# A graph attention layer on 8 cores: the first row half three blocks ahead, and products of tiles 0 to 3 between the second halves

## The chip, the cores and the metric

The kernel runs on all 8 NeuronCores of one Trainium2 chip. Each core computes 1024 of the 8192 output rows from the whole of x and its own 1024 rows of the adjacency matrix. There is no exchange between cores. The metric is the device time in microseconds of the slowest core. Three timed runs of the kernel before gave a median of 225.43 us (225.22 to 225.91).

## The reference

One graph attention layer with a residual and a layer norm, N = 8192 nodes and 256 features, all float32:

```python
h = x @ W.T
src = h @ a1
dst = h @ a2
e = jax.nn.leaky_relu(src[:, None] + dst[None, :], negative_slope=0.2)
e = jnp.where(adj == 0, jnp.float32(-9e15), e)
attention = jax.nn.softmax(e, axis=1)
x = _layernorm(x + attention @ h, axis=-1)      # eps 1e-5, no affine part
```

The matrix `adj` holds 0 and 1, about two ones in a thousand, with the diagonal set.

## The kernel before

The neighbours (8192) are cut into 64 blocks of 128, and a core's 1024 rows lie along the free axis in two halves of 512. The exponential of the leaky ReLU is written as a maximum of two products, so that one VectorE instruction makes the unnormalised weights of a block (`w`, L573, 128 neighbours x 1024 rows) and another adds them to the row sums (`sum_ps`, L607). TensorE multiplies the weights with x and sums in PSUM (`acc`, two halves of two banks each), over all 64 blocks. Only then is the sum multiplied with W ("products", L800), eight tiles of 128 rows, and each tile is divided by its row sum, added to x and normalised.

Two kinds of block feed TensorE. Whole blocks (13 of 64, all at or before block 55) are multiplied in float32 (L766). The others are parted: ScalarE rounds `w` to `w_hi` (L497), GpSimd makes the rest `w_lo = w - w_hi` (L416), and TensorE makes three passes (L752): w_hi with x_hi, w_hi with x_lo, and last w_lo with x_hi. A pass has 2 matmuls of 512 columns for each half of the rows. The third pass waits on `lo_ready`, which GpSimd raises. The last eight blocks, 56 to 63, are all parted. GpSimd makes the rests in block order, and a ring of four slots holds `w`, `w_hi` and `w_lo`.

The engines run in parallel, each through its own instructions in the order in which they are written; semaphores join them. At the end the order of TensorE is given by `pe_round` and the constant `TAIL` (before: 1). The blocks up to 64 - TAIL take both halves of the rows. Then come the first halves of the last TAIL blocks, which raise `half_done`, eight small matmuls that turn the row sums (L816), and the second halves, each of which raises `block_done`. Then come the eight products, tile by tile (tiles 0 to 3 lie in the first half of the rows and 4 to 7 in the second), with a small matmul that counts unsafe values (L827) between tile 3 and tile 4.

What follows a product:

- ScalarE copies the finished half of `acc` from PSUM to `y` (L515, one copy for each half), and a product waits for the copy of its half (`y_ready`). `y` uses two slots of `w`.
- Tiles 0, 2 and 4: ScalarE scales the product by one over the row sum ("divide", L534), and GpSimd adds the result to the rows of x in `res` (L425).
- Tiles 1, 3, 5, 6 and 7: VectorE does both in one instruction ("residual", L652).
- Tiles are normalised in four groups of two, g = 0 to 3. VectorE takes the statistics of both tiles (L680) and joins them (L683). ScalarE takes the square root of the variance ("std", L522), and VectorE makes the reciprocal (L637) and the offset (L639). ScalarE then normalises the group's two tiles (L540), and SyncE writes them out. For g = 3 VectorE does the last step itself (L643).

A bank of a product is used again: tile t + 4 takes the bank of tile t, and TensorE waits until that one has been read (`wait_product_used`). The queues of ScalarE and VectorE in this part are written out by hand in the loops that the change edits.

Of the kernel before, what the change touches and what calls it, by code (L numbers as in the profile page):

```python
# [46 lines left out]
TILES = ROWS // P  # L47
HALVES = 2
BANK = ROWS // HALVES
HALF_TILES = TILES // HALVES  # L50
BLOCKS = N // P
# [34 lines left out]
X_SLOTS = 2  # L86
POOL_DST = (1,)
VEC_DST = tuple(m for m in range(BATCHES) if m not in POOL_DST)
TAIL = 1
NORM_ENDS = [2, 4, 6, 8]  # L90
NORMS = len(NORM_ENDS)
ACT_TILES = (0, 2, 4)
# [12 lines left out]
def gat_kernel(nc, x_quads, adj, x_rows, x_rows_t, W_a, W_t, out):  # L105
# [3 lines left out]
    with ExitStack() as ctx:  # L109
# [40 lines left out]
        acc = ctx.enter_context(nc.psum_tensor("acc", [P, HALVES, FK, BANK], F32))  # L150
# [15 lines left out]
        w_t_loaded = sem("w_t_loaded")  # L166
# [317 lines left out]
        def act_round(act, r):  # L484
            if r == 1:
                act_scale_x(act, 1, 0)
                act_x_hi(act, 1, 0)
                act_scale_x(act, 1, 1)
            for b in range(BLOCKS):
                if r == 1:  # L490
                    act.wait_ge(arg_ready, b + 1)
                    nc.scalar.activation(w[:, b % RING, :], w[:, b % RING, :], ACT.Exp).then_inc(exp_ready, 1)
                if b not in WHOLE:
                    act.wait_ge(w_ready, r * BLOCKS + b + 1)
                    if made_before(r, b, RING) > 0:
                        act.wait_ge(block_done, made_before(r, b, RING))
                    nc.scalar.copy(w_hi[:, b % RING, :], w[:, b % RING, :]).then_inc(hi_ready, 1)  # L497

                if b in SCALE_AT:
                    act_scale_x(act, r, SCALE_AT[b])  # L500
                if b in X_HI_AT:
                    act_x_hi(act, r, X_HI_AT[b])
                if r == 0:
                    for m, part in DOTS_AT.get(b, ()):
                        act_dst(act, m, part)

            act.wait_ge(summed, (r + 1) * BLOCKS)
            nc.scalar.copy(row_sum_parts[:, :], sum_ps[:, :]).then_inc(sums_copied, 1)
            nc.scalar.preload_act_table(ACT.Sqrt)
            for h in range(HALVES):  # L510
                if h == 0:
                    act.wait_ge(half_done, r + 1)
                else:
                    act.wait_ge(block_done, (r + 1) * BLOCKS)
                nc.scalar.copy(y[:, h, :, :], acc[:, h, :, :]).then_inc(y_ready, 1)  # L515
            act.wait_ge(row_sum_ready, r + 1)
            act_divide(act, r, 0)
            act_divide(act, r, 1)
            for g in range(NORMS):
                act.wait_ge(var_ready, r * NORMS + g + 1)  # L520
                part = norm_tiles(g)
                nc.scalar.activation(std[:, 0, part], mean_var[:, part, 1], ACT.Sqrt,  # L522
                                     bias=eps[:, 0:1]).then_inc(std_ready, 1)
                if g + 2 < NORMS:
                    act_divide(act, r, g + 2)
                if g + 1 < NORMS:
                    act_normalise(act, r, g)

        def act_divide(act, r, g):

# [124 lines left out]
        def vec_epilogue(dve, r, norm):  # L655
# [17 lines left out]
            for g in range(NORMS):  # L673
                tiles = range(TILES)[norm_tiles(g)]
                for t in tiles:
                    if t in ACT_TILES:
                        dve.wait_ge(res_pool, r * len(ACT_TILES) + ACT_TILES.index(t) + 1)
                    else:
                        wait_product_used(dve, r, t)
                    last = nc.vector.bn_stats(bn[:, t, :], res[:, t, :])  # L680
                norm(last)
                for t in tiles:
                    last = nc.vector.bn_aggr(mean_var[:, t, :], bn[:, t, :])  # L683
                last.then_inc(var_ready, 1)

                if g + 1 < NORMS:
                    vec_residual(dve, r, g + 1)
                vec_finish(dve, r, g, norm)
                if r == 0 and g == 0:
                    dve.wait_ge(worst_counted, 1)  # L690
                    nc.vector.tensor_scalar(unsafe[:, :], count[:, 0:1], 0.0, None, ALU.is_gt).then_inc(flag_ready, 1)
# [93 lines left out]
                last = pe_pass(b, h, x_hi, w_lo, final=True)  # L785
            return last

        def pe_products(pe, r, h):

            pe.wait_ge(y_ready, r * HALVES + h + 1)  # L790
            for t in range(h * HALF_TILES, (h + 1) * HALF_TILES):
                if h >= 1:
                    wait_product_used(pe, r, t - HALF_TILES)
                elif t == 1 and r == 0:
# [9 lines left out]
        def pe_round(pe, r):  # L804
# [10 lines left out]
            for t in range(TILES):  # L815
                last = nc.tensor.matmul(turned_sums[:, t, :], row_sum_parts[:, t * P:(t + 1) * P],  # L816
                                        ones[:, 0:2], start=True, stop=True)
            last.then_inc(sums_turned, 1)
            for b in range(BLOCKS - TAIL, BLOCKS):
                pe_block(pe, r, b, (1,)).then_inc(block_done, 1)  # L820
            if r == 0:
                pe.wait_ge(w_t_loaded, 16)
            pe_products(pe, r, 0)
            if r == 0:

                pe.wait_ge(worst_ready, 1)
                nc.tensor.matmul(count, ones[:, :], found[:, 4:5].to_broadcast([P, 2]),  # L827
                                 start=True, stop=True).then_inc(worst_counted, 1)
            pe_products(pe, r, 1)

        @block.tensor
        def _(pe):
# [57 lines left out]
```

## Time and profile before

| | before |
|---|---|
| median of 3 timed runs | 225.43 us |
| time of the profiled execution | 225.25 us |
| its span, slowest core | 223.4 us (the cores: 222.3 to 223.4) |
| TensorE busy | 210.4 us, 94% |
| VectorE busy | 189.8 us, 85% |
| GpSimd busy | 147.9 us, 66% |
| ScalarE busy | 131.9 us, 59% |
| mean granted TensorE clock of the cores | 0.977 to 0.987 |

The span runs from the first to the last instruction or transfer in the profile; the execution's own time is 1.85 us longer. PE is TensorE, PEld its weight loads, DVE VectorE, ACT ScalarE, POOL GpSimd, SPq the queue of SyncE. Times in a row are in us from the start of the span. Instructions of an engine overlap a little in their records: the next one may start before the last one's duration is over. Nearly all of the span is the loop over the blocks; the part that the change touches is the last 25 us.

### The profile page before, as it was taken

Reading aid. Unit: us, or ns where it says so; the run is one execution under the profiler, and the core shown is the slowest. Engines: PE = TensorE matmul, PEld = TensorE weight load, DVE = VectorE, ACT = ScalarE, POOL = GpSimd, SP = SyncE. Lnnn points to the kernel's source line nnn. Section 1 sums busy time; section 2 is a strip of 40 time slices with the busy share of each in tenths; the row PEclk is TensorE's granted clock in tenths of the full one; section 3 lists DMA queues with packets and bytes.
Section 4 is the critical chain, followed back from the end, with each engine's and each line's share of the span. In section 5 each row is a group of like instructions: output and inputs, shape, how many; then the busy total and the mean of one; then the engine's idle time right before and its main releaser. Section 6 shows DMA issues by size and latency. Waiting matters only on the chain.

```text
span 223.4 us, 2661 instructions; the slowest of 8 cores (222.3 to 223.4 us)
## 1 busy us (share of the span) xinstructions
PE 210.4 (94%) x780; PEld 146.2 (65%) x780; DVE 189.8 (85%) x195; ACT 131.9 (59%) x307; POOL 147.9 (66%) x72
## 2 busy tenths in 40 slices
PE   8899998999999999999999999999999999999940
PEld 7335365575857577676868585858585858888830
DVE  0167999999999898989898999989898999990581
ACT  2163748785953866666666666566666766451370
POOL 0034366977776788786969595959596999991210
PEclk9999999999999999999999999999999999999995
DMA  5999999999999999565656996647474610000033
GB/s 117 260 355 330 347 320 334 341 328 309 326 296 290 238 286 279 181 199 175 199 167 205 290 270 177 240 125 224 139 230 144 209 74 0 0 3 0 0 101 100
DMA packets 14789, 45.86 MB, mean 205 GB/s; under 512 B 1328, under 2 KB 3888, under 8 KB 14768
## 3 DMA queue, kind: packets, MB, share of 16 engines
q1 hardware_dynamic: 14768, 45.62, 65.4%
q14 instruction: 13, 0.11, 0.2%
q8 instruction: 8, 0.13, 0.2%
HBM read 44.57 MB, written 1.05 MB: 204 GB/s over the span
## 4 chain that ended last, share of the span: by engine, by line
PE 62%; DVE 11%; issue 9%; DMA 7%; SPq 4%; POOL 4%; ACT 1%; DVEq 0%; ACTq 0%; POOLq 0%
PE acc L752 43%; PE acc L766 15%; DMA adj_sb<-adj 7%; DVE sum_ps L607 5%; DVE x_work L298 4%; POOL w_lo L416 2%; SPq L346 2%; POOL x_lo L305 2%; SPq L354 1%; PE sum_ps L800 1%; ACT res L540 1%; PE row_ps L800 1%; PE sum_ps L816 1%; SPq L372 1%; DVE res L652 0%
## 5 line engine op out<-in xcount | busy, mean ns | idle before, releaser
L416 POOL TENSOR_TENSOR w_lo<-w,w_hi 128x1024 fp32r<-128x1024 f32 x48 | 114.7, 2403 | 35.3 <-ACT w_hi L497 25.7
L497 ACT CAST w_hi<-w 128x1024 fp32r<-128x1024 f32 x48 | 50.4, 1051 | 58.3 <-DVE w L573 58.1
L573 DVE SCALAR_TENSOR_TENSOR w<-row_ps,node_q,adj_sb 128x1024 f32<-128x1024 f32 x63 | 80.4, 1276 | 1.4 <-DMA adj_sb<-adj 1.4
L607 DVE SCALAR_TENSOR_TENSOR sum_ps<-w,node_v,sum_ps 128x1024 f32<-128x1024 f32 x63 | 80.5, 1278 | 0.2
L766 PE MATMUL acc<-w,x_whole 128*128 128x512 f32 x128 | 57.7, 593 | 0.7 <-DVE w L583 0.3
L752 PE MATMUL acc<-w_hi,x_hi 128*128 128x512 f32 x192 | 57.4, 420 | 0.0
L752 PE MATMUL acc<-w_lo,x_hi 128*128 128x512 f32 x192 | 52.8, 396 | 2.3 <-POOL w_lo L416 2.3
L752 PE MATMUL acc<-w_hi,x_lo 128*128 128x512 f32 x192 | 51.5, 389 | 0.0
L752 PEld LDWEIGHTS acc<-w_hi,x_hi 128*128 128x128 f32 x192 | 35.7, 188 | 14.2 <-issue 7.7
L752 PEld LDWEIGHTS acc<-w_lo,x_hi 128*128 128x128 f32 x192 | 35.3, 188 | 13.1 <-POOL w_lo L416 6.2
L766 PEld LDWEIGHTS acc<-w,x_whole 128*128 128x128 f32 x128 | 24.1, 189 | 26.4 <-issue 23.2
L752 PEld LDWEIGHTS acc<-w_hi,x_lo 128*128 128x128 f32 x192 | 36.0, 188 | 7.7
L305 POOL TENSOR_TENSOR x_lo<-x_work,x_hi 128x768 fp32r<-128x768 f32 (+2 forms) x16 | 30.3, 1894 | 7.4 <-ACT x_hi L482 7.4
L453 ACT ACTIVATE x_work<-x_work 128x256 f32<-128x256 f32 x64 | 26.0, 407 | 10.7 <-DVE x_work L298 10.0
L298 DVE TENSOR_TENSOR x_work<-x_sb,dst_vec 128x1024 f32<-128x1024 f32 (+1 forms) x16 | 24.1, 1506 | 8.4 <-POOL x_lo L305 6.5
L475 ACT ACTIVATE x_work<-x_sb,node_v 128x256 f32<-128x256 f32 x47 | 20.3, 496 | 0.1
L482 ACT CAST x_hi<-x_work 128x768 fp32r<-128x768 f32 (+2 forms) x16 | 13.3, 832 | 0.2
L453 ACT ACTIVATION_READ_ACCUMULATOR x_work<-x_work 128x1 f32 x64 | 12.0, 187 | 0.0
L298 POOL TENSOR_TENSOR x_work<-x_sb,dst_vec 128x512 f32<-128x512 f32 x1 | 1.3, 1266 | 13.6 <-DMA x_sb<-x_quads 13.6
L425 POOL TENSOR_TENSOR res<-res,divided 128x256 f32<-128x256 f32 x3 | 2.2, 727 | 9.4 <-ACT divided L534 9.4
L745 PE MATMUL row_ps<-rows_t,src_vec 128*128 128x512 f32 x8 | 5.9, 910 | 0.6 <-DMA rows_t<-x_rows_t 0.6
L475 ACT ACTIVATE x_whole<-x_sb,node_v 128x256 f32<-128x256 f32 x13 | 6.4, 493 | 0.0
(55 smaller groups left out, 70.6 us busy)
## 6 DMA issues: line engine op xcount, KB each, us to landing
adj_sb<-adj SPq DMA_DIRECT2D x64, 512.0 KB, 5.0
x_sb<-x_quads SPq DMA_DIRECT2D x7, 1024.0 KB, 14.3
rows_t<-x_rows_t SPq DMA_DIRECT2D x2, 512.0 KB, 7.7
res<-x_rows SPq DMA_DIRECT2D x1, 1024.0 KB, 8.5
out<-res SPq DMA_DIRECT2D x4, 256.0 KB, 3.2
x_sb<-x_quads SPq DMA_DIRECT2D x2, 256.0 KB, 8.9
x_sb<-x_quads SPq DMA_DIRECT2D x1, 512.0 KB, 10.3
w_a<-W_a SPq DMA_DIRECT2D x1, 258.0 KB, 2.7
```

The source lines that it names most:

```text
L298: ops.tensor_tensor(work(m), x_blocks(m), dst_vec[:, :].unsqueeze(1).broadcast_to([P, len(batch(m)), F]), ALU.mult).then_inc(made, 1)
L305: nc.gpsimd.tensor_tensor(x_place(x_lo, m), part_work(m), x_place(x_hi, m).bitcast(F32), ALU.subtract).then_inc(x_lo_ready, 1)
L416: nc.gpsimd.tensor_tensor(w_lo[:, b % RING, :], w[:, b % RING, :], w_hi[:, b % RING, :].bitcast(F32), ALU.subtract).then_inc(lo_ready, 1)
L453: last = nc.scalar.activation(work(m)[:, k, :], work(m)[:, k, :], ACT.Copy, accum_out=dst[:, b:b + 1])
L475: last = nc.scalar.activation(to, x_sb[:, b, :], ACT.Copy, scale=node_v[:, b:b + 1])
L482: nc.scalar.copy(x_place(x_hi, m), part_work(m)).then_inc(x_hi_ready, 1)
L497: nc.scalar.copy(w_hi[:, b % RING, :], w[:, b % RING, :]).then_inc(hi_ready, 1)
L573: nc.vector.scalar_tensor_tensor(w[:, b % RING, :], row_ps[:, :], node_q[:, b:b + 1], adj_block(b).bitcast(U32), ALU.max, ALU.min).then_in ...
L607: made = nc.vector.scalar_tensor_tensor(sum_ps[:, :], w[:, b % RING, :], v, sum_ps[:, :], ALU.mult, ALU.add)
L745: last = nc.tensor.matmul(row_ps[:, at], src_vec[:, k, 0:1].to_broadcast([P, P]), rows_t[:, k, at], start=(k == 0), stop=(k == FK - 1))
L752: last = nc.tensor.matmul(acc[:, h, f, :], x_part[:, b % X_RING, f * P:(f + 1) * P], w_part[:, b % RING, h * BANK:(h + 1) * BANK], start=F ...
L766: last = nc.tensor.matmul(acc[:, h, f, :], x_whole[:, WHOLE.index(b) % WHOLE_SLOTS, f * P:(f + 1) * P], w[:, b % RING, h * BANK:(h + 1) * ...
```

## The change

The first halves of the last three blocks (61, 62, 63) now run ahead of their second halves (TAIL 1 to 3). The products of tiles 0 and 1 are issued behind the second half of block 61, and those of tiles 2 and 3 behind the second half of block 63. Before, all products stood behind the second half of block 63, so tiles 2 and 3 stand where they stood. The wait for the transfer of W goes to before the second halves. ScalarE's copy of the second half of `acc` moves from behind the first copy to behind the normalisation of group 0, and the divides of tiles 2 and 4 stand later. VectorE's residual of tile 3 goes behind reciprocal and offset of group 0.

```diff
-TAIL = 1
+TAIL = 3
...
-            for h in range(HALVES):
-                if h == 0:
-                    act.wait_ge(half_done, r + 1)
-                else:
-                    act.wait_ge(block_done, (r + 1) * BLOCKS)
-                nc.scalar.copy(y[:, h, :, :], acc[:, h, :, :]).then_inc(y_ready, 1)
+            act.wait_ge(half_done, r + 1)
+            nc.scalar.copy(y[:, 0, :, :], acc[:, 0, :, :]).then_inc(y_ready, 1)
             act.wait_ge(row_sum_ready, r + 1)
             act_divide(act, r, 0)
-            act_divide(act, r, 1)
             for g in range(NORMS):
                 act.wait_ge(var_ready, r * NORMS + g + 1)
                 part = norm_tiles(g)
                 nc.scalar.activation(std[:, 0, part], mean_var[:, part, 1], ACT.Sqrt,
                                      bias=eps[:, 0:1]).then_inc(std_ready, 1)
-                if g + 2 < NORMS:
-                    act_divide(act, r, g + 2)
+                if 1 <= g and g + 1 < NORMS:
+                    act_divide(act, r, g + 1)
                 if g + 1 < NORMS:
                     act_normalise(act, r, g)
+                if g == 0:
+
+                    act.wait_ge(block_done, (r + 1) * BLOCKS)
+                    nc.scalar.copy(y[:, 1, :, :], acc[:, 1, :, :]).then_inc(y_ready, 1)
+                    act_divide(act, r, 1)
...
-                if g + 1 < NORMS:
+                if 1 <= g and g + 1 < NORMS:
                     vec_residual(dve, r, g + 1)
                 vec_finish(dve, r, g, norm)
+                if g == 0:
+                    vec_residual(dve, r, 1)
...
-        def pe_products(pe, r, h):
-
+        def pe_products(pe, r, tiles):
+
+            h = tiles[0] // HALF_TILES
             pe.wait_ge(y_ready, r * HALVES + h + 1)
-            for t in range(h * HALF_TILES, (h + 1) * HALF_TILES):
+            for t in tiles:
...
+            if r == 0:
+                pe.wait_ge(w_t_loaded, 16)
             for b in range(BLOCKS - TAIL, BLOCKS):
                 pe_block(pe, r, b, (1,)).then_inc(block_done, 1)
-            if r == 0:
-                pe.wait_ge(w_t_loaded, 16)
-            pe_products(pe, r, 0)
+                if b == BLOCKS - TAIL:
+                    pe_products(pe, r, range(0, 2))
+            pe_products(pe, r, range(2, HALF_TILES))
...
-            pe_products(pe, r, 1)
+            pe_products(pe, r, range(HALF_TILES, TILES))
```

TensorE's instructions in a row, before, from the last pass of block 62 on; `row_sum_parts` is a copy of the row sums, and `w` as the input of a product is `y`:

```order
L752 MATMUL acc<-w_lo,x_hi 128x512 x4
L752 MATMUL acc<-w_hi,x_hi 128x512 x2
L752 MATMUL acc<-w_hi,x_lo 128x512 x2
L752 MATMUL acc<-w_lo,x_hi 128x512 x2
L816 MATMUL sum_ps<-ones,row_sum_parts 128x2 x8
L752 MATMUL acc<-w_hi,x_hi 128x512 x2
L752 MATMUL acc<-w_hi,x_lo 128x512 x2
L752 MATMUL acc<-w_lo,x_hi 128x512 x2
L800 MATMUL sum_ps<-w_t,w 128x256 x2
L800 MATMUL row_ps<-w_t,w 128x256 x4
L800 MATMUL sum_ps<-w_t,w 128x256 x2
```

The first row is of both halves, the next three are the first half of block 63. Now, from the last pass of the first half of block 62 on:

```order
L754 MATMUL acc<-w_lo,x_hi 128x512 x2
L754 MATMUL acc<-w_hi,x_hi 128x512 x2
L754 MATMUL acc<-w_hi,x_lo 128x512 x2
L754 MATMUL acc<-w_lo,x_hi 128x512 x2
L819 MATMUL sum_ps<-ones,row_sum_parts 128x2 x8
L754 MATMUL acc<-w_hi,x_hi 128x512 x2
L754 MATMUL acc<-w_hi,x_lo 128x512 x2
L754 MATMUL acc<-w_lo,x_hi 128x512 x2
L803 MATMUL sum_ps<-w_t,w 128x256 x2
L803 MATMUL row_ps<-w_t,w 128x256 x2
L754 MATMUL acc<-w_hi,x_hi 128x512 x2
```

Counted from the start of block 61, the third pass of block 63 now has 16 matmuls ahead of it (6 for each first half of 61 and 62, and 4 of its own), where it had 28 (12, 12 and 4); the turned sums and the products of tiles 0 and 1 come earlier too, and two second halves stand between the products of tile 1 and tile 2.

ScalarE's instructions in a row, before, from the copies of `acc` (`w<-acc`, which is `y`) on; the divides are of tiles 0, 2 and 4, by the bank that they read:

```order
L515 COPY w<-acc 128x1024 x2
L534 ACTIVATE divided<-sum_ps,row_sum 128x256
L534 ACTIVATE divided<-row_ps,row_sum 128x256
L522 ACTIVATE std<-mean_var,eps 128x2
L534 ACTIVATE divided<-sum_ps,row_sum 128x256
L540 ACTIVATE res<-res,offset,std 128x256 x2
L522 ACTIVATE std<-mean_var,eps 128x2
L540 ACTIVATE res<-res,offset,std 128x256 x2
```

And now:

```order
L511 COPY w<-acc 128x1024
L534 ACTIVATE divided<-sum_ps,row_sum 128x256
L517 ACTIVATE std<-mean_var,eps 128x2
L540 ACTIVATE res<-res,offset,std 128x256 x2
L526 COPY w<-acc 128x1024
L534 ACTIVATE divided<-row_ps,row_sum 128x256
L517 ACTIVATE std<-mean_var,eps 128x2
L534 ACTIVATE divided<-sum_ps,row_sum 128x256
L540 ACTIVATE res<-res,offset,std 128x256 x2
```

The second copy and the divide of tile 2 now stand behind std and normalisation of group 0, and the divide of tile 4 stands behind the std of group 1 instead of behind that of group 0.

## Rows read from the trace of the kernel before

**Rows 1.** Page, parts 2 and 4: granted clock in 40 slices; shares of the chain.
```profile
PEclk9999999999999999999999999999999999999995
PE 62%; DVE 11%; issue 9%; DMA 7%; SPq 4%; POOL 4%; ACT 1%; DVEq 0%; ACTq 0%; POOLq 0%
```
**Rows 2.** Timeline, TensorE, blocks 62 and 63: start, duration, engine, line, what, count.
```profile
200.54 1.07 PE L752 MATMUL acc<-w_hi,x_hi 128*128 128x512 f32 x4
...
203.26 0.62 PE L752 MATMUL acc<-w_hi,x_hi 128*128 128x512 f32 x2
...
204.62 1.84 PE L816 MATMUL sum_ps<-ones,row_sum_parts 128*128 128x2 f32 x16
```
**Rows 3.** Timeline, GpSimd, the rests of blocks 59 to 63.
```profile
190.34 11.88 POOL L416 TENSOR_TENSOR w_lo<-w,w_hi 128x1024 fp32r<-128x1024 f32 x5
```
**Rows 4.** Waits of TensorE (total, times, longest); timeline of one such wait.
```profile
PE acc L752 <- POOL w_lo L416: 2.3, 7, 0.6
...
28.57 2.40 POOL L416 TENSOR_TENSOR w_lo<-w,w_hi 128x1024 fp32r<-128x1024 f32 x1 [0.66 <-ACT w_hi L497]
...
31.02 1.20 PE L752 MATMUL acc<-w_lo,x_hi 128*128 128x512 f32 x4 [0.31 <-POOL w_lo L416]
...
32.05 1.07 PE L752 MATMUL acc<-w_hi,x_hi 128*128 128x512 f32 x4
```
**Rows 5.** Timeline, TensorE, second half of block 63 and the products.
```profile
206.32 0.71 PE L752 MATMUL acc<-w_hi,x_hi 128*128 128x512 f32 x2
...
207.78 1.02 PE L800 MATMUL sum_ps<-w_t,w 128*128 128x256 f32 x4
...
208.64 1.89 PE L800 MATMUL row_ps<-w_t,w 128*128 128x256 f32 x8
...
210.36 1.03 PE L800 MATMUL sum_ps<-w_t,w 128*128 128x256 f32 x4
...
211.37 1.11 PE L800 MATMUL sum_ps<-w_t,w 128*128 128x256 f32 x4
...
214.04 1.03 PE L800 MATMUL sum_ps<-w_t,w 128*128 128x256 f32 x4
```
**Rows 6.** Timeline, ScalarE, VectorE and GpSimd behind the products.
```profile
207.97 1.01 ACT L515 COPY w<-acc 128x1024 f32<-128x1024 f32 x1 [2.14 <-PE acc L752]
...
208.90 0.47 ACT L534 ACTIVATE divided<-sum_ps,row_sum 128x256 f32<-128x256 f32 x1
209.51 0.73 POOL L425 TENSOR_TENSOR res<-res,divided 128x256 f32<-128x256 f32 x1 [7.29 <-ACT divided L534]
209.77 0.48 DVE L652 SCALAR_TENSOR_TENSOR res<-row_ps,row_sum,res 128x256 f32<-128x256 f32 x1 [2.03 <-PE row_ps L800]
...
210.28 0.75 DVE L680 BATCH_NORM_STATS2 bn<-res 128x6 f32<-128x256 f32 x2
...
211.07 0.25 DVE L683 BATCH_NORM_AGGREGATE mean_var<-bn 128x2 f32<-128x6 f32 x2
...
211.35 0.29 ACT L522 ACTIVATE std<-mean_var,eps 128x2 f32<-128x2 f32 x1 [0.31 <-DVE mean_var L683]
...
212.89 1.08 ACT L540 ACTIVATE res<-res,offset,std 128x256 f32<-128x256 f32 x2
...
213.87 0.29 ACT L522 ACTIVATE std<-mean_var,eps 128x2 f32<-128x2 f32 x1
...
214.19 0.17 DVE L637 RECIPROCAL std<-std 128x2 f32<-128x2 f32 x1 [0.33 <-ACT std L522]
...
214.47 0.74 DVE L680 BATCH_NORM_STATS2 bn<-res 128x6 f32<-128x256 f32 x2
214.58 1.09 ACT L540 ACTIVATE res<-res,offset,std 128x256 f32<-128x256 f32 x2 [0.43 <-DVE offset L639]
...
215.78 0.48 DVE L652 SCALAR_TENSOR_TENSOR res<-sum_ps,row_sum,res 128x256 f32<-128x256 f32 x1
...
218.07 0.73 DVE L643 TENSOR_SCALAR res<-res,mean_var,std 128x256 f32<-128x256 f32 x2
```

## The prediction, made before the changed kernel was run

> **What bounds the kernel now.** I read the page's chain first, then the timeline of the last 25 us engine by engine. The chain is TensorE's for 62% of the span, and the granted clock is full in every slice but the last, in which TensorE has nothing left to do [rows 1]. So up to the products the matmul stream sets the time, and the change leaves its amount alone. What it can alter is idle time inside the stream, and the way from the products to the last write. The reader should see two things there.
>
> First, a block costs TensorE 203.26 - 200.54 = 2.72 us, half a block 204.62 - 203.26 = 1.36 us, half of a pass 0.455 us [rows 2]. GpSimd makes the rests of blocks 59 to 63 in one piece without a gap, and the last is done at 190.34 + 11.88 = 202.22 [rows 3]. TensorE wants it at 203.26 + 4 x 0.227 = 204.17: the slack is 1.95 us.
>
> Second, behind the products stands a chain that is as long as the products themselves: divide, GpSimd's addition, statistics, std, reciprocal, offset, normalisation [rows 6]. The last product ends at 214.04 + 1.03 = 215.07 [rows 5], the last VectorE instruction at 218.07 + 0.73 = 218.80, and the execution takes 225.25, 6.45 us more, which stays as it is.
>
> **The change part by part.**
>
> *First halves ahead.* Block 61 began at 200.54 - 2.72 = 197.82, both before and after the change. Three first halves put the third pass of block 63 at 197.82 + 2 x 1.36 + 0.91 = 201.45, where it stood at 204.17. GpSimd is done at 202.22 and nothing in the change makes it earlier: its 11.88 us of work begin long before. (Block 62 wants its rest at 200.09 and has it at about 202.22 - 2.37 = 199.85, so it doesn't wait.) What such a wait costs is seen earlier in the trace [rows 4]: GpSimd ended at 28.57 + 2.40 = 30.97, TensorE went on at 31.02, 0.05 later, and the next pass came 1.03 us after that, where four matmuls otherwise take 0.91, so 0.12 more. The turned sums then begin at 202.22 + 0.05 + 0.12 + 0.455 = 202.85, against 201.91 without a wait: **TensorE loses 0.94 us**. Against before (204.62) they are 1.77 us earlier.
>
> The bounds of that term: 0.8 (no restart cost) and 1.1 (the restart costs as much again).
>
> For the clock, rows 4 show seven waits of this kind (the longest 0.6 us of TensorE idle), and rows 1 show the clock full through all of them. The Trainium skill (TensorE: Matmul & The Clock Gate, "What's actually happening") says that the gate's default state is the throttled one, and that an idle TensorE falls back to 1.2 GHz. If one wait of 0.9 us did that, the 13 us of TensorE work behind it would run slower, and the time could go up by several us; by the rows it doesn't, and I give this 1 in 100.
>
> *Products of tiles 0 and 1 early.* The second half of block 61 begins at 206.32 - 1.77 = 204.55 and product 0 at 207.78 - 1.77 = 206.01 [rows 5]. The copy of the first half is long done: it begins at about 203.06 and takes 1.01 us [rows 6]. The wait for W costs nothing, since its transfer goes out with the load of block 44. Product 1 begins at 206.01 + 0.86 = 206.87. Two half blocks follow, 207.73 to 210.45, then product 2. From product 2 (208.64 + 0.86 = 209.50 before) on, TensorE's stream is the old one, 0.95 us later: tile 4 could begin at 211.37 + 0.95 = 212.32, and the last product ends at 216.02.
>
> *The chain behind them, in ScalarE's new order*, each step by the distance between the same two instructions in rows 6:
> - Product 0 ends at 206.01 + 1.02 = 207.03; divide of tile 0 from 207.06 to 207.53; GpSimd 0.14 later, 207.67 to 208.40.
> - Residual of tile 1: before it began 1.13 after its product did (209.77 - 208.64), so 206.87 + 1.13 = 208.00. Statistics of group 0: + 0.51 = 208.51. Join: + 0.79 = 209.30. std: + 0.28 = 209.58.
> - Reciprocal: + 0.32 = 209.90 (VectorE is free now, since tile 3 has been moved behind it). Normalisation, with the offset between: + 0.39 (214.58 - 214.19) = 210.29.
> - **Only now the copy of the second half**, + 0.98 = 211.27 to 212.28. The last block was done at about 210.6, so the copy waits some 0.6 us for ScalarE's queue. Tile 4 could begin at 212.32: TensorE just doesn't wait, or waits 0.1 us.
> - **Divide of tile 2 behind it**: + 0.93 = 212.20 to 212.67. GpSimd 212.81 to 213.54, statistics of group 1 at 213.58 (GpSimd's end + 0.04, as at 210.28 before).
> - Join + 0.79 = 214.37, std of group 1 + 0.28 = 214.65 to 214.94. **The divide of tile 4 is queued behind this std**. Its product has been ready since about 212.32 + 1.11 = 213.43, and ScalarE has stood still since 212.67, as it waits for the statistics of group 1. Divide at about 214.85 (queued instructions overlap by 0.1) to 215.32, GpSimd 215.46 to 216.19, statistics of group 2 at 216.23.
>
> Before, the statistics of group 2 began at 214.47 [rows 6]. So this point is **1.76 us later**. From there the order is the old one in all engines (residuals of tiles 6 and 7, reciprocal, offset, group 3), and tiles 6 and 7, whose products are done at 216.02 at the latest, are wanted after 217. The whole remainder moves by 1.76.
>
> *The first copy* no longer has the second one behind it, and *tile 3's residual* runs in VectorE's idle time before 213.58: no cost. The early write of group 0 is not the last one, so it gives nothing. The count of unsafe values stands at about 212.2 and releases nobody on this path.
>
> **Sum:** 225.25 + 1.76 = 227.01 for an execution like the profiled one. The median of the three runs is 0.18 above it, which gives 227.19; I put 227.1. Of the 1.76, TensorE's wait makes 0.94, and ScalarE's order the other 0.82. Without either, the earlier start of tiles 0 and 1 would still give nothing at the end, as the last tiles need the last products.
>
> The other terms have small unknowns: three places where an overlap is assumed (0.1 each), the copy's wait, and whether block 63 is followed by a matmul that starts slowly, as at 206.32 (0.71 for 2, against 0.62 at 203.26). Together plus or minus 0.4. The likeliest case's own range is 226.4 to 227.7.
>
> **The rivals.**
>
> 1. *TensorE's stream sets the end.* If the chain behind product 0 were shorter than I make it, only TensorE's 0.95 us would count: last product at 216.02, its residual at 216.04, against an old start of 215.78 [rows 6], so + 0.3 (0.26) and 225.6. For it: the products end only 3.7 us before the last instruction, and 94% of the span is TensorE. The Trainium skill (Perfetto Trace Analysis, "Optimization Strategies") says that the aim is to keep the matmul engine as busy as possible, and by that rule alone the price of this change would be the idle time that it adds. Against it: the gap on ScalarE between 212.67 and 214.65 and the divide of tile 4 behind it follow from the queue, not from a duration. 9 in 100.
>
> 2. *No wait for block 63's rest, ScalarE's order as forecast.* 227.1 - 0.94 = 226.2. For it: spans of GpSimd are rough. Against it: rows 4 have TensorE starting 0.05 us behind the end of such a span, so the ends are good, and the five rests run without a gap. 9 in 100.
>
> 3. *Faster: neither wait is there.* Then TensorE ends at 215.07 as before, and VectorE, which before took tile 7 only at 215.78 because of the queue ahead of it, takes it at 215.1: - 0.7, so 224.7. Its place is the residual of tile 7; it decides if GpSimd ends block 63 before 201.4 and the statistics of group 2 start before 214. Rows 3 and the sum above speak against both. 4 in 100.
>
> 4. *A longer wait at the copy.* If the copy of the second half ends more than 0.1 us later than 212.28 (a later product 0, a slower normalisation), TensorE stands still before tile 4, and tiles 5 to 7 with it. A further 0.5 to 1.5 us, so 227.6 to 228.6. 5 in 100.
>
> **How the numbers follow.** Forecast 72, rivals 9, 9, 4 and 5, the clock 1. A measurement of this kernel can tell about 0.3%, 0.68 us, from no change. Slower by more than that (over 226.1): forecast 72, rival 4 and the clock 6, half of rival 2, 5 of 9, makes 83. Within: rival 1 and the rest of rival 2, 13. Faster: 4. The range from 226.0 to 228.0 leaves out rivals 1 and 3 (13), a part of rival 2 (2 to 3) and of rival 4 and the clock (3).
>
> **What would show each step right or wrong** in the profile of the changed kernel:
> - TensorE idle before the third pass of block 63, released by GpSimd's w_lo, the turned sums 0.94 us after the point at which they would follow without a gap. If there is no such gap, rival 2 or 3.
> - The copy of the second half beginning right behind the normalisation of group 0, and not released by TensorE.
> - ScalarE idle for about 2 us before the std of group 1, released by VectorE's statistics, and the divide of tile 4 directly behind that std. GpSimd's third addition about 2 us after the product of tile 4.
> - From the start of the statistics of group 2 to the last VectorE instruction the same 4.33 us as before (218.80 - 214.47). If the end moves by less than these statistics do, the chain that I take for the critical one isn't.
> - The forecast is wrong if the last product releases a residual directly (rival 1), or if the granted clock falls before the products are done.

## The result, and the profile after

The changed kernel is slower: median 227.98 us (227.48 to 229.15, 4 runs) against 225.47 us for the kernel before (4 runs), ratio 1.010 with a 95% interval of 1.007 to 1.013. The forecast was slower, 227.1 us, in a range of 226.0 to 228.0.

| | before | after |
|---|---|---|
| time of the profiled execution | 225.25 us | 227.48 us |
| its span, slowest core | 223.4 us | 225.7 us |
| spans of the cores | 222.3 to 223.4 | 223.6 to 225.7 |
| TensorE busy | 210.4 us | 211.3 us |
| TensorE waiting for GpSimd's rests (L754, L752 before) | 2.3 us | 2.8 us |

The other engines' busy times did not move: VectorE 189.8, ScalarE 131.9 and GpSimd 147.9 us in both. The last row but one of the table already points at a surprise, since the change adds no matmul: TensorE is busy 0.9 us longer. The cores also lie twice as far apart as before. So two profiles of the changed kernel have to be read, that of a typical core and that of the slowest one.

The first is core 4, span 224.4 us. On it GpSimd ends the last rest at 190.36 + 11.87 = 202.23, where core 3 of the kernel before had it at 202.22 [rows 3], so that its times can be laid beside the old ones without a shift. Timeline (start, duration, engine, line, what, count, idle time before with its releaser):

```profile
190.36 11.87 POOL L416 TENSOR_TENSOR w_lo<-w,w_hi 128x1024 fp32r<-128x1024 f32 x5
...
202.28 0.73 PE L754 MATMUL acc<-w_lo,x_hi 128*128 128x512 f32 x2 [0.58 <-POOL w_lo L416]
...
202.85 1.84 PE L819 MATMUL sum_ps<-ones,row_sum_parts 128*128 128x2 f32 x16
...
206.03 1.03 PE L803 MATMUL sum_ps<-w_t,w 128*128 128x256 f32 x4
...
208.54 0.75 DVE L680 BATCH_NORM_STATS2 bn<-res 128x6 f32<-128x256 f32 x2
...
210.34 1.09 ACT L540 ACTIVATE res<-res,offset,std 128x256 f32<-128x256 f32 x2 [0.43 <-DVE offset L639]
...
211.33 0.99 ACT L526 COPY w<-acc 128x1024 f32<-128x1024 f32 x1
...
212.38 1.13 PE L803 MATMUL sum_ps<-w_t,w 128*128 128x256 f32 x4
...
213.53 0.75 DVE L680 BATCH_NORM_STATS2 bn<-res 128x6 f32<-128x256 f32 x2 [0.56 <-POOL res L425]
...
214.60 0.30 ACT L517 ACTIVATE std<-mean_var,eps 128x2 f32<-128x2 f32 x1 [1.90 <-DVE mean_var L683]
214.80 0.45 ACT L534 ACTIVATE divided<-sum_ps,row_sum 128x256 f32<-128x256 f32 x1
...
215.07 1.03 PE L803 MATMUL sum_ps<-w_t,w 128*128 128x256 f32 x4
...
215.33 0.73 POOL L425 TENSOR_TENSOR res<-res,divided 128x256 f32<-128x256 f32 x1 [1.84 <-ACT divided L534]
216.09 0.75 DVE L680 BATCH_NORM_STATS2 bn<-res 128x6 f32<-128x256 f32 x2 [0.81 <-POOL res L425]
...
219.70 0.73 DVE L643 TENSOR_SCALAR res<-res,mean_var,std 128x256 f32<-128x256 f32 x2
```

The reader is to see the two places of the forecast. The third pass of block 63 is released by GpSimd, and the turned sums follow at 202.85. ScalarE's second copy has no releaser beside it: it starts behind the normalisation, though block 63 was done at about 210.65, some 0.7 us earlier. ScalarE then stands still for 1.90 us until the std of group 1, and the divide of tile 4 comes only after it. The last VectorE instruction begins at 219.70, where it was 218.07 [rows 6]: **1.63 us later on a typical core**.

The second is core 2, the slowest, which sets the time. GpSimd was done there at 201.74, half a microsecond earlier than on core 4, and yet its span is 1.3 us longer. Its windows (stretch, length, TensorE's busy time and count of matmuls, granted clock, share of DMA, GB/s):

```profile
202.00:204.00 2.00, 2.00 (x18) 1.00 0.00 0
204.00:206.00 2.00, 2.00 (x7) 0.54 0.00 0
206.00:208.00 2.00, 2.00 (x8) 0.60 0.00 0
208.00:210.00 2.00, 2.00 (x10) 1.00 0.00 0
```

And a piece of its timeline:

```profile
204.06 1.10 PE L754 MATMUL acc<-w_hi,x_hi 128*128 128x512 f32 x2
204.96 1.05 PE L754 MATMUL acc<-w_hi,x_lo 128*128 128x512 f32 x2
205.81 1.05 PE L754 MATMUL acc<-w_lo,x_hi 128*128 128x512 f32 x2
206.66 1.48 PE L803 MATMUL sum_ps<-w_t,w 128*128 128x256 f32 x4
```

The granted clock falls to half (1.2 instead of 2.4 GHz) right behind the turned sums and stays there for most of 204 to 208. Passes that start 0.45 us apart at full clock start 0.85 to 0.90 apart, and two matmuls have a record of 1.05 us instead of 0.62 [rows 2, 5]. From the end of GpSimd's last rest to the last VectorE instruction it is 19.06 us on this core and 17.44 to 17.49 on the other seven (15.84 to 15.99 in the kernel before): **the spell costs the slowest core 1.6 us**. "Spell" stands below for such a stretch of half clock before the products end.

The kernel before had a fall of its own, of another size. Rows 1 are of core 3, whose clock stayed full; core 2 kept it too. On the other six cores the granted clock was 0.81 from 210 to 212 us on until TensorE was done. Core 4, windows in the same columns:

```profile
210.00:212.00 2.00, 2.00 (x12) 0.92 0.00 0
212.00:214.00 2.00, 2.00 (x9) 0.81 0.00 0
```

Their products end 13.43 to 13.56 us after GpSimd's last rest instead of 12.85, but the last VectorE instruction begins only 0.05 to 0.15 us later (15.90 to 15.99 against 15.84 and 15.85). So it hardly touches the comparison. No core of the changed kernel or of an experiment shows this level there, and what brings it stays open.

### The profile page after: what moved, and what is told of

The parts are those of the page before. It is cut to its first block and busy times, and to the rows that moved or that the text cites. A ratio compares the mean times of both kernels' runs of the same rounds, so it can differ in the third digit from the quotient of the medians.

```text
span 225.7 us, 2662 instructions; the slowest of 8 cores (223.6 to 225.7 us)
## 1 busy us (share of the span) xinstructions
PE 211.3 (94%) x780; PEld 146.8 (65%) x780; DVE 189.8 (84%) x195; ACT 131.9 (58%) x307; POOL 147.9 (66%) x72
## 3 DMA queue, kind: packets, MB, share of 16 engines
HBM read 44.57 MB, written 1.05 MB: 202 GB/s over the span
## 5 line engine op out<-in xcount | busy, mean ns | idle before, releaser
L754 PE MATMUL acc<-w_hi,x_hi 128*128 128x512 f32 x192 | 58.3, 423 | 0.0
L754 PE MATMUL acc<-w_lo,x_hi 128*128 128x512 f32 x192 | 53.7, 399 | 2.8 <-POOL w_lo L416 2.8
L754 PE MATMUL acc<-w_hi,x_lo 128*128 128x512 f32 x192 | 52.4, 392 | 0.0
L754 PEld LDWEIGHTS acc<-w_hi,x_hi 128*128 128x128 f32 x192 | 35.8, 189 | 14.2 <-issue 7.7
L754 PEld LDWEIGHTS acc<-w_lo,x_hi 128*128 128x128 f32 x192 | 35.5, 189 | 14.1 <-POOL w_lo L416 7.2
L754 PEld LDWEIGHTS acc<-w_hi,x_lo 128*128 128x128 f32 x192 | 36.3, 189 | 7.9
```

Of the source, the lines that this page charges most:

```text
L754: last = nc.tensor.matmul(acc[:, h, f, :], x_part[:, b % X_RING, f * P:(f + 1) * P], w_part[:, b % RING, h * BANK:(h + 1) * BANK], start=F ...
```

## The experiments

My theory had two parts by then. The first is the forecast's: TensorE's wait for GpSimd, and a chain of fixed length behind product 0 that goes through ScalarE's queue. The second was new: the wait, right ahead of the small matmuls of the turned sums, sometimes brings a spell of half clock. Each kernel was timed 6 to 13 times beside runs of the kernel before on the same chip (medians 225.79 us for e1 to e4, 225.88 for e5 to e8, 225.84 for e9 to e11), and its ratio is to those. "Median core" is the median over all cores and timed runs of a kernel, and "slowest above median" is how far the slowest core of a run stands above it, as a mean over the runs (for the kernel before 0.9 in the first and last group and 1.2 in that of e5 to e8). The traces are of one execution of each kernel. "Undisturbed" is a core without a spell.

**e1. The rest of block 63 in two halves.**

```diff
+                    if b == BLOCKS - 1:
+                        for h, made in enumerate((last_lo_half, lo_ready)):
+                            at = slice(h * BANK, (h + 1) * BANK)
+                            nc.gpsimd.tensor_tensor(w_lo[:, b % RING, at], w[:, b % RING, at],
+                                                    w_hi[:, b % RING, at].bitcast(F32), ALU.subtract).then_inc(made, 1)
...
+            if b == BLOCKS - 1 and tuple(halves) == (0,):
+                pe.wait_ge(last_lo_half, r + 1)
```

> The changed kernel, in which GpSimd makes the rest of block 63 in two halves of the rows and releases the first one by itself, so that TensorE's wait before the third pass of block 63 should go. Theory A (two costs that add: TensorE's wait, and the chain from product 0 through ScalarE's queue, plus a spell of half clock on some core, which comes out of that wait followed by the small matmuls of the turned sums): no wait, turned sums at 201.9 where they were at about 202.85, the last VectorE instruction 0.9 us earlier than on a core of the changed kernel without the spell (17.48 us after the end of GpSimd's last rest becomes about 16.5), no core at half clock between 200 and 212 us, 226.0 us (225.8 to 226.3). Rival B (the spell of half clock has nothing to do with the wait): the chain is 0.9 us shorter, but spells stay on one core in eight or so, and the median is 227.0 to 227.2. Rival C (ScalarE's queue alone sets the time): no gain, 227.9.

Measured: 226.6 us, ratio 1.0036 (1.0011 to 1.006). No wait, no spell, and the last VectorE instruction begins 16.33 to 16.48 us after GpSimd's last rest. That distance flatters the change a little, since GpSimd takes 11.99 to 12.02 us for the five rests now and 11.84 to 11.89 before. From the start of these five rests it is 28.35 to 28.49 us, and 29.30 to 29.36 on the undisturbed cores of the changed kernel: the wait was worth 0.93 us, as a mean over the cores. The median core is 0.5 us above that of the kernel before, where the changed kernel had 1.5. Theory A holds, though the median time is 0.3 above its range; the kernel before was 0.3 slower beside it, too. Timeline of core 4 of this kernel, TensorE without a gap up to the turned sums:

```profile
201.63 2.55 POOL L420 TENSOR_TENSOR w_lo<-w,w_hi 128x512 fp32r<-128x512 f32 x2
...
202.86 0.61 PE L761 MATMUL acc<-w_hi,x_lo 128*128 128x512 f32 x2
...
203.32 0.61 PE L761 MATMUL acc<-w_lo,x_hi 128*128 128x512 f32 x2
...
203.77 1.84 PE L829 MATMUL sum_ps<-ones,row_sum_parts 128*128 128x2 f32 x16
```

**e2. Two blocks ahead.**

```diff
-TAIL = 3
+TAIL = 2
```

> The changed kernel with two blocks ahead instead of three (TAIL = 2): block 63's third pass comes at 202.81, after GpSimd's 202.22, so there is no wait, but product 0 begins at about 206.42 instead of 206.01. Theory A: the last VectorE instruction begins 13.67 us after product 0, as on the undisturbed cores of the changed kernel, so it ends 0.4 us later than there, no spell of half clock, 227.3 us (227.0 to 227.6). Rival D (the price of the change is TensorE's idle time): 0.94 us less than an undisturbed core of the changed kernel, 226.0 us.

Measured: 227.45 us, ratio 1.0068 (1.0044 to 1.0091). The last VectorE instruction begins 13.66 to 13.68 us after product 0 on all eight cores, as it does on all seven undisturbed cores of the changed kernel. TensorE doesn't wait for GpSimd, and there is no spell. But another wait came, which I had not expected: on all eight cores TensorE is idle for 1.24 us ahead of tile 4, because the copy of the second half stands behind the normalisation in ScalarE's queue. Core 0:

```profile
210.73 1.09 ACT L540 ACTIVATE res<-res,offset,std 128x256 f32<-128x256 f32 x2 [0.43 <-DVE offset L639]
...
211.73 0.99 ACT L526 COPY w<-acc 128x1024 f32<-128x1024 f32 x1
...
212.77 1.13 PE L803 MATMUL sum_ps<-w_t,w 128*128 128x256 f32 x4 [1.24 <-ACT w L526]
```

So the 226.0 us of rival D are out, and GpSimd's rest is not the only cost. The kernel is not free of idle time on TensorE, though, and does not by itself tell that idle time from the chain; e6 does.

**e3. The orders of ScalarE and VectorE alone.**

```diff
-TAIL = 3
+TAIL = 1
```

> The changed kernel with TAIL = 1: TensorE's order is that of the kernel before, and the new orders of ScalarE and VectorE stand alone. Theory A: product 0 begins at 207.78 as before and the last VectorE instruction 13.67 us after it, at 221.45, 3.4 us later than before: 228.7 us (228.2 to 229.1). TensorE waits about 2.7 us for the copy of the second half. Rival D (only idle time that the first halves bring counts): 225.4 us.

Measured: 229.49 us, ratio 1.0158 (1.0126 to 1.019), 0.4 above the range of theory A. The median core is 3.5 us above that of the kernel before, as expected, and on the undisturbed cores the last VectorE instruction comes 13.65 to 13.66 us after product 0. But four of the eight cores had a spell of half clock, which I had not expected here. Core 0, timeline:

```profile
211.90 0.28 PE L832 MATMUL acc<-found,ones 128*128 128x2 f32 x2
...
213.73 0.99 ACT L526 COPY w<-acc 128x1024 f32<-128x1024 f32 x1
...
214.78 1.75 PE L803 MATMUL sum_ps<-w_t,w 128*128 128x256 f32 x4 [2.60 <-ACT w L526]
```

Its windows, in the same columns as above:

```profile
212.00:214.00 2.00, 0.18 (x3) 1.00 0.00 0
214.00:216.00 2.00, 1.22 (x4) 0.79 0.38 131
216.00:218.00 2.00, 2.00 (x6) 0.50 0.04 8
```

TensorE waits 2.60 us for the copy, and on these four cores the clock falls afterwards. So a long wait can bring a spell without the turned sums beside it (only the two records of L832 stand there). It costs less at this place: from product 0 to the last VectorE instruction it is 14.07 to 14.09 us, 0.4 more than without, though the products end 1.7 us later. The 1.24 us of e2 at the same place brought no spell on eight cores.

**e4. The turned sums behind the second half of block 61.**

```diff
-            pe.wait_ge(sums_copied, r + 1)
-            for t in range(TILES):
-                last = nc.tensor.matmul(turned_sums[:, t, :], ...)
-            last.then_inc(sums_turned, 1)
...
                 if b == BLOCKS - TAIL:
+                    pe.wait_ge(sums_copied, r + 1)
+                    for t in range(TILES):
+                        last = nc.tensor.matmul(turned_sums[:, t, :], ...)
+                    last.then_inc(sums_turned, 1)
```

> The changed kernel with the eight small matmuls of the turned sums behind the second half of block 61 instead of ahead of it. TensorE's wait for block 63's rest stays, as does the start of product 0 (206.0). Theory A1 (the spell of half clock needs the wait and the nearly empty small matmuls next to each other): no core at half clock between 200 and 212 us, 226.9 us (226.7 to 227.2), the cores' spans closer together. Rival A2 (the wait alone brings the spell): as the changed kernel, 227.9 us, with a spell on some cores.

Measured: 227.28 us, ratio 1.0059 (1.0036 to 1.0083), 0.08 above the range of theory A1. TensorE's wait is there on all cores (from GpSimd's end to the last VectorE instruction 17.44 to 17.48 us, as on the undisturbed cores of the changed kernel), no core has a spell, and the slowest core stands 0.9 us above the median core (1.7 in the changed kernel, 0.9 in the kernel before). Core 3, timeline:

```profile
202.79 0.72 PE L754 MATMUL acc<-w_lo,x_hi 128*128 128x512 f32 x2 [0.56 <-POOL w_lo L416]
...
203.35 0.63 PE L754 MATMUL acc<-w_hi,x_hi 128*128 128x512 f32 x2
...
204.75 1.84 PE L824 MATMUL sum_ps<-ones,row_sum_parts 128*128 128x2 f32 x16
```

Its windows:

```profile
202.00:204.00 2.00, 1.44 (x7) 1.00 0.03 8
204.00:206.00 2.00, 2.00 (x16) 1.00 0.00 0
```

The same wait and the same small matmuls, with 1.4 us more of dense work between them, leave the clock alone.

**e5. The changed kernel again**, beside the next three.

> The changed kernel once more, beside the others of this job. Theory A (a TensorE wait of 0.95 us right ahead of the turned sums now and then brings a spell of half clock on single cores): the median core is 1.5 us longer than the median core of the kernel before, the slowest core stands 1.3 to 1.7 us above the median core (0.9 in the kernel before and in the kernel with the sums later), and 227.6 to 228.1 us. Rival E (the spell of the first profile was chance): the slowest core stands 0.9 above the median core and the time is 227.2 to 227.4 us.

Measured: 228.88 us, ratio 1.0118 (1.0089 to 1.0147). Six of eight cores had a spell in the profiled execution, so that even the median core is 2.4 us longer than in the kernel before. That is above what theory A gave, and rival E is out: the spell is frequent. The two cores without one have 17.44 and 17.48 us, the six with one 18.98 to 19.10.

**e6. The divide of tile 4 ahead of the wait for group 1.**

```diff
             for g in range(NORMS):
+                if g == 1:
+                    act_divide(act, r, 2)
                 act.wait_ge(var_ready, r * NORMS + g + 1)
...
-                if 1 <= g and g + 1 < NORMS:
-                    act_divide(act, r, g + 1)
```

> The changed kernel with ScalarE's divide of tile 4 ahead of its wait for the statistics of group 1. Theory A (the queue of ScalarE is the second cost): the divide begins at the end of product 4, GpSimd's third addition 0.9 us after that, statistics of group 2 begin 0.9 us earlier, and the last VectorE instruction 12.8 us after product 0 instead of 13.67; median core 0.9 us below that of the changed kernel. Rival D (only TensorE's idle time counts): no change against the changed kernel.

Measured: 228.34 us, ratio 1.0118 (1.008 to 1.0155). The mechanism is as expected on every undisturbed core: 12.77 to 12.79 us from product 0 to the last VectorE instruction, where it was 13.67. The time shows little of it (e5: 228.88), because three of the eight cores had a spell (one span of 226.2 us, the other seven 223.1 to 225.1). Core 3, which had none:

```profile
213.66 0.75 DVE L680 BATCH_NORM_STATS2 bn<-res 128x6 f32<-128x256 f32 x2 [0.55 <-POOL res L425]
213.68 0.47 ACT L534 ACTIVATE divided<-sum_ps,row_sum 128x256 f32<-128x256 f32 x1 [0.85 <-PE sum_ps L803]
214.23 0.72 POOL L425 TENSOR_TENSOR res<-res,divided 128x256 f32<-128x256 f32 x1 [0.60 <-ACT divided L534]
...
215.34 0.74 DVE L680 BATCH_NORM_STATS2 bn<-res 128x6 f32<-128x256 f32 x2
```

The divide is released by the product now, and the statistics of group 2 begin 1.68 us after those of group 1, not 2.56 (216.09 - 213.53 on core 4 of the changed kernel). They no longer wait for GpSimd. This is the cleanest point against rival D: TensorE's wait is as long as before and its products end as late (13.84 to 13.89 us after GpSimd's last rest on the undisturbed cores of both kernels), and yet the last VectorE instruction begins 2.70 to 2.72 us after them instead of 3.59 to 3.61.

**e7. The copy of the second half and the divide of tile 2 first as well**: the block under `if g == 0:` stands ahead of `act_normalise` instead of behind it.

> As the last, and the copy of the second half and the divide of tile 2 stand ahead of the normalisation of group 0 as well. Theory A: the copy begins at the end of block 63, released by TensorE; statistics of group 1 0.6 us earlier than in the changed kernel, but those of group 2 only 1.0 us earlier in all (0.1 more than with tile 4's divide alone), since the product of tile 5 and GpSimd's third addition now bound them. Last VectorE instruction 12.7 us after product 0. If the gains simply add, it is 12.2.

Measured: 228.34 us, ratio 1.009 (1.0057 to 1.0122). The undisturbed cores have 12.61 to 12.64 us from product 0 on, 1.04 less than the changed kernel: the gains don't add. The median core is only 0.65 us above that of the kernel before, and the slowest stands 2.7 above the median: two cores had a spell, one of them a double one. The cores of the profiled execution:

```profile
core 2: 222.6 us, clock 0.986
core 3: 227.1 us, clock 0.981
core 4: 224.1 us, clock 0.993
core 5: 223.2 us, clock 0.994
...
core 7: 224.4 us, clock 0.985
```

Core 3 alone sets the time of this execution, 2.7 us above the next slowest core (224.4 us).

**e8 and e11. All of it: e7 with the rest of block 63 in two halves**, run twice.

> The last kernel together with the rest of block 63 in two halves, so that neither TensorE's wait nor ScalarE's queue is left. Theory A: TensorE ends its products as early as the kernel before did, the median core is 0.5 us below that of the kernel before (1.07 less than the last kernel), no spell of half clock in the last 25 us, and the ratio to the kernel before is 0.998 (0.996 to 1.0). If the end is bound by something that I have not seen, it is the kernel before's time or more.

> e8 once more, to narrow its interval. Theory A: ratio to the kernel before 0.998, no core at half clock in the last 25 us before the products end.

Measured: 225.33 us, ratio 0.9985 (0.9961 to 1.0009), and 225.37 us, ratio 0.9977 (0.9954 to 1.0). No wait, no spell on sixteen cores. The median core is 0.2 us below the kernel before in both. The 0.5 of the expectation was too much, as it took 1.07 us for the wait: with 0.93 the median core of e7, 0.65 above the kernel before, comes to 0.28 below it. From the start of the five rests to the last VectorE instruction it is 27.26 to 27.39 us on all sixteen cores, and 27.70 to 27.86 in the kernel before. The slowest of the eight cores had 223.5 us of span in both profiled executions. Core 4 of e8, whose products end at 214.29 + 1.03 = 215.32:

```profile
209.95 1.01 ACT L531 COPY w<-acc 128x1024 f32<-128x1024 f32 x1 [0.78 <-PE acc L761]
...
212.76 0.47 ACT L541 ACTIVATE divided<-sum_ps,row_sum 128x256 f32<-128x256 f32 x1 [0.45 <-PE sum_ps L813]
...
213.62 0.48 DVE L659 SCALAR_TENSOR_TENSOR res<-row_ps,row_sum,res 128x256 f32<-128x256 f32 x1 [0.42 <-PE row_ps L813]
...
214.29 1.03 PE L813 MATMUL sum_ps<-w_t,w 128*128 128x256 f32 x4
...
217.89 0.73 DVE L650 TENSOR_SCALAR res<-res,mean_var,std 128x256 f32<-128x256 f32 x2
```

Copy, divide and residual are all released by TensorE here. From the end of the last product to the last VectorE instruction it is 2.57 us, where it was 3.00 in the kernel before (218.07 - 215.07, [rows 5, 6]) on the two cores with a full clock.

**e9. e7 with the turned sums later**, as in e4.

> The kernel with copy and divides first (e7) and the turned sums behind the second half of block 61. TensorE's wait of 0.95 us for block 63's rest stays. Theory A1 (the spell of half clock needs the wait right ahead of the small matmuls): no core at half clock between 200 and 212 us, the slowest core 0.9 to 1.1 us above the median core where it was 2.7 in e7, and 226.4 us where e7 had 228.3. Rival A2 (the wait alone brings the spell): two or three of eight cores with a spell and 227.5 us or more.

Measured: 226.52 us, ratio 1.0016 (0.999 to 1.0041). No spell on eight cores, the slowest core 1.0 above the median. Against e7 this moves eight small matmuls behind one half block and takes 1.8 us off the time, while TensorE's wait and the order of every other engine stay.

**e10. e7 at TAIL = 2.**

> The kernel with copy and divides first (e7) at TAIL = 2, so without a wait for block 63's rest and without the rest in halves. Theory A: the products end as early as in the kernel before, the last VectorE instruction 2.6 to 2.8 us after the end of the last product, no spell: within 0.2 us of e8, ratio to the kernel before 0.998. If a chain from product 0 (which begins 1.35 us later than in e8) still bound it, it would be 1 us or more above e8.

Measured: 225.49 us, ratio 0.9981 (0.9958 to 1.0005), median core 0.3 us below the kernel before, no spell, last VectorE instruction 2.59 to 2.61 us after the last product. From the start of the five rests it is 27.28 to 27.40 us. It equals e8 without splitting the rest. Its product 0 comes later, and with ScalarE's queue mended that costs nothing.

The spells, over all profiled executions. The waits are TensorE's idle time as the rows show it; that for GpSimd delays the turned sums by about 0.9 us:

| idle time and small matmuls | kernels | cores with a spell |
|---|---|---|
| wait of 0.53 to 0.67 us for GpSimd, one pass, then the small matmuls | changed, e5, e6, e7 | 12 of 32 (1, 6, 3, 2 of 8) |
| the same wait, small matmuls 1.4 us later | e4, e9 | 0 of 16 |
| small matmuls, no wait | before, e1, e8, e10, e11 | 0 of 40 |
| wait of 1.24 us ahead of tile 4, small matmuls without a wait | e2 | 0 of 8 |
| wait of 2.60 us ahead of tile 4, small matmuls without a wait | e3 | 4 of 8 |

## Why the prediction was right, and which step of it failed

The direction and the two costs were right, and the typical core came out within 0.13 us of the sum. The step on the clock failed. Step by step, on core 4, whose GpSimd ends at the same time as the one that the forecast was worked out from:

- *TensorE loses 0.94 us to GpSimd.* Turned sums forecast at 202.85, measured at 202.85. e1, which takes the wait away, gains 0.93 us.
- *Product 0* forecast at 206.01, measured 206.03. *Statistics of group 0* 208.51, measured 208.54.
- *The copy of the second half behind the normalisation* forecast at 211.27, measured 211.33. Tile 4 then began at 212.38, forecast 212.32: TensorE doesn't wait, so rival 4 did not come (it did in e2, with 1.24 us).
- *Statistics of group 1* forecast at 213.58, measured 213.53. *Divide of tile 4* forecast at 214.85, measured 214.80, behind a standstill of ScalarE of 1.90 us.
- *Statistics of group 2* forecast at 216.23, measured 216.09, and from there to the last VectorE instruction (219.70 + 0.73) 4.34 us, forecast 4.33.
- *The end 1.76 us later*: 1.63 on a typical core. e6 and e7 show the parts of ScalarE's share: the divide of tile 4 gives back 0.89 us, and the copy and tile 2 another 0.15 only, since by then the product of tile 5 releases VectorE. That makes 1.04 us for ScalarE's order, where the forecast had 0.82. With the 0.93 for TensorE's wait it is 0.3 to 0.4 more than the end moved, which is the next point.
- *Without either cost the earlier start "would still give nothing at the end"*: this was a little off. e8 and e10, which have neither cost, reach the last VectorE instruction about 0.4 us earlier than the kernel before, counted from the start of the five rests, and their median cores are 0.2 to 0.3 us shorter.

**The step that failed is the one on the clock.** The forecast took from rows 4 that seven waits with a full clock behind them would make the eighth harmless, and gave the fall 1 in 100. But core 2 fell to half clock in the very first profile, and so did 12 of 32 cores over the four kernels with this wait. The rule that the forecast set beside it (the Trainium skill, TensorE: Matmul & The Clock Gate, "What's actually happening": the throttled state is the default, and an idle TensorE falls back to 1.2 GHz) agrees with these cores in its direction. By the rows the new wait is no longer than the longest old one: 0.53 to 0.67 us of idle time against 0.6 (the other six had 0.2 to 0.3). The difference that the runs show is in what follows. Behind each of the seven old waits stood dense passes of 512 columns; behind the new one stand two matmuls and then the turned sums, small matmuls of two columns that the profile counts as busy. e4 and e9 show that this order matters. The size was off too: such a spell costs its core 1.6 us, and not "several", as the clock is back before the products of tiles 2 and 3.

This step also explains most of why 227.98 was measured and not 227.1. The metric is the slowest of eight cores, so what strikes one core in three strikes nearly every run. In the four runs of the changed kernel the slowest core stood 1.7 us above the median core as a mean, 0.9 in the kernel before. That 227.98 still lies in the range, by 0.02 us, is luck: the same kernel in e5, with 228.88, lies above it.

Rival 3 fell in the first profile, as the wait is there, and so did rival 1: on the undisturbed cores 3.6 us lie between the end of the products and the last VectorE instruction, where it was 3.0, and e6 takes 0.89 us off with TensorE's stream unchanged. The rule that the forecast named with rival 1 (the Trainium skill, Perfetto Trace Analysis, "Optimization Strategies": keep the matmul engine as busy as possible) has its case in e2 against e10: with the same order on TensorE, ScalarE's mended queue takes away TensorE's 1.24 us of idle time, and the time falls by 2 us (227.45 to 225.49). e6 shows a gain of another kind beside it, made while TensorE's idle time stays as it is.

What stays open: why six cores had a spell in one profiled execution and one in the other, and where the 0.81 of the kernel before comes from. That the kernels e8 (run again as e11) and e10 beat the kernel before is likely, as the ratios are all 0.998 or 0.999, but it is not shown: each interval ends at 1.0 or just above it, and e10 and e11 were compared with the same runs of the kernel before.

## What to carry to other kernels

Work that is run ahead needs its inputs ahead too: before a block is moved 2.7 us forward, look at the slack of each of its producers. In a queue that is written by hand, an instruction whose input is ready must not stand behind one that waits for a longer chain; here two such places cost 1.0 us (13.67 to 12.63 us from product 0 on), and with both mended the later product 0 of e10 cost nothing. And where the slowest of several cores counts, look at every core's granted clock before one median time is explained, for a short wait of TensorE next to matmuls of a few columns can cost more than the wait itself: here 1.6 us on the core that it struck, against 0.93.

## What the runs showed of the hardware that I had not expected

A wait of TensorE of 0.53 to 0.67 us (idle time as the rows show it) left the clock at its full level on 16 cores of 16 when 1.4 us more of dense matmuls stood between it and sixteen records of small matmuls (1.84 us), and brought a fall to half on 12 of 32 when they didn't. The same small matmuls without a wait brought no fall to half on 40 cores. A wait of 1.24 us ahead of tile 4 did nothing on 8 cores, and one of 2.60 us at the same place brought the fall on 4 of 8. The fall came behind the cause, not in it: at 204 us on core 2, where the wait had ended at 201.79. On one core (e7, core 3) the spell was twice as long and cost 3.3 us (19.69 us from GpSimd to the last VectorE instruction, against 16.39 to 16.45 on the undisturbed cores).

The clock can also fall without any wait: on six of eight cores of the kernel before it went to 0.81 some 210 to 212 us after the start, in the middle of gapless matmuls, and two cores of the same execution kept it full.
